# Layer 1 scores and the experts' third tiles placed in different parts of the matmul array

### What does this kernel compute?

```python
# layer 0 experts: 8 experts, cap = 320 rows each, F = 1024
h = gelu(einsum('ecd,edf->ecf', buf, w1) + b1, exact)
out = einsum('ecf,efd->ecd', h, w2) + b2
# layer 1 attention: 16 heads of width 16, causal
scores = (q_rotated @ k_rotated) / sqrt(16), masked to the lower triangle
attn = softmax(scores)
attn = attn where attn >= the 13th largest of its row, else 0; renormalised
out = attn @ v, then @ Wo
```

### What does the change do?

The third tile of expert h = 1 goes to partitions 64 to 127 of its bank, and the matmuls of the two third tiles alternate after the four other tiles. VectorE evicts them last. In layer 1 the eight causal blocks are regrouped over the three banks, and in bank q head j writes partition quarter (j + q) mod 4. The score matmuls go block by block in an order that alternates between the banks. The matmul with the values is split by bank, since the heads now lie in another order in each: 20 matmuls of 64 or 128 columns in place of 8 of 128 or 256.

```diff
-        o_psum, o_r = sig("expert_out_psum", 3), sig("expert_out_r", 3)
+        o_psum, o_r = turns("expert_out_psum", 3), turns("expert_out_r", 3)
+        LAST = CAP - 2 * P
...
-                    for t, (s0, n) in enumerate(SLOTS):
+                    for t, (s0, n) in enumerate(SLOTS[0:2]):
...
+                for j in range(FT):
+                    for b in B:
+                        h = b[1]
+                        last = pe.matmul(bank[h][2][LAST * h:LAST * (h + 1), 0:D], hid[h][:, j, 2 * P:CAP], w2[h][:, j, :],
+                                         start=(j == 0), stop=(j == FT - 1))
+                        if j == FT - 1:
+                            last.then_inc(o_psum.sems[h], 1)
...
+                for b in B:
+                    h = b[1]
+                    r = slice(LAST * h, LAST * (h + 1))
+                    dve.wait_ge(*o_psum(b))
+                    dve.tensor_tensor(outr[h][r, 2, :], bank[h][2][r, 0:D], b2[h][r, :], ALU.add).then_inc(o_r.sems[h], 1)
...
-        BANKS = [(7, 6, 0), (5, 4, 3), (2, 1)]
+        BANKS = [(7, 6), (5, 4), (3, 2, 1, 0)]
+
+
+        def quarter(j, q):
+            return (j + q) % GH
...
-                    for (o, n), k in zip(SPAN, BLOCK):
+                    for k in (7, 5, 3, 6, 4, 2, 1, 0):
+                        o, n = SPAN[BLOCK.index(k)]
+                        q = o // 512
                         for j in range(GH):
-                            r0 = HR * j
-                            last = pe.matmul(bank[h][o // 512][r0:r0 + HR, o % 512:o % 512 + n], qkT[h][r0:r0 + RD, gr, 0, HR * k:HR * (k + 1)],
+                            r0, c0 = HR * j, HR * quarter(j, q)
+                            last = pe.matmul(bank[h][q][c0:c0 + HR, o % 512:o % 512 + n], qkT[h][r0:r0 + RD, gr, 0, HR * k:HR * (k + 1)],
                                              qkT[h][r0:r0 + RD, gr, 1, 0:n], start=False, stop=True, skip_group_check=True)
...
-                    for s in range(TB):
-                        rows = keptT[h][:, s * W1:(W1, W1 + W0)[s]].rearrange("p (k a r) -> p k a r", a=GH, r=HR)
-                        for j in range(GH):
-
-                            last = pe.matmul(bank[h][3][32 * j:32 * j + 32, s * P:S], vals[h][:, s, gr * GH + j, :], rows[:, :, j, :],
-                                             start=(s == 0), stop=(s == TB - 1))
+                    for q, k0, k1 in ((2, 0, 4), (1, 4, 6), (0, 6, 8)):
+
+                        for s in range(TB if k0 >= 4 else 1):
+                            rows = keptT[h][:, s * W1:(W1, W1 + W0)[s]].rearrange("p (k a r) -> p k a r", a=GH, r=HR)
+                            for j in range(GH):
+                                last = pe.matmul(bank[h][3][32 * j:32 * j + 32, HR * k0:HR * k1], vals[h][:, s, gr * GH + j, :],
+                                                 rows[:, k0 - 4 * s:k1 - 4 * s, quarter(j, q), :], start=(s == 0), stop=(s == TB - 1 or k0 < 4))
```

More of the change, by code:

```diff
@@ L1173, in store @@
                 sp.dma_start(expert_rows[bass.ds(n * CAP, 2 * P), :].rearrange("(t p) d -> p t d", p=P), outr[h][:, 0:2, :]).then_inc(done, 16)
-                sp.dma_start(expert_rows[bass.ds(n * CAP + 2 * P, CAP - 2 * P), :], outr[h][0:CAP - 2 * P, 2, :]).then_inc(done, 16)
+                sp.dma_start(expert_rows[bass.ds(n * CAP + 2 * P, LAST), :], outr[h][LAST * h:LAST * (h + 1), 2, :]).then_inc(done, 16)
             for h in range(2):
@@ L1297, in _ @@
                                              start=(j == 0), stop=(j == FT - 1))
-                        last.then_inc(o_psum.sem, 1)
+                        last.then_inc(o_psum.sems[h], 1)
[5 more added lines that the diff above has]
+                        if j == FT - 1:
+                            last.then_inc(o_psum.sems[h], 1)
                 for b in B:
@@ L1353, in _ @@
                     dve.wait_ge(*out_sent(b, 0))
-                    for t, (s0, n) in enumerate(SLOTS):
+                    for t in range(2):
                         dve.wait_ge(*o_psum(b, t + 1))
-                        dve.tensor_tensor(outr[h][0:n, t, :], bank[h][t][0:n, 0:D], b2[h][0:n, :], ALU.add).then_inc(o_r.sem, 1)
+                        dve.tensor_tensor(outr[h][:, t, :], bank[h][t][:, 0:D], b2[h][:, :], ALU.add).then_inc(o_r.sems[h], 1)
+                for b in B:
[3 more added lines that the diff above has]
+                    dve.tensor_tensor(outr[h][r, 2, :], bank[h][2][r, 0:D], b2[h][r, :], ALU.add).then_inc(o_r.sems[h], 1)
 def layer1(nc, a, g, used):
```

### What did one profiled run look like?

How to read it: one execution, slowest core, us unless ns; L and a number is a source line. 1 busy time by engine, 2 the same in 40 slices (tenths; PEclk the granted TensorE clock), 3 DMA queues, 4 the chain that set the end, 5 groups by cost and what they waited for, 6 DMA issues and landing times. The chain is left out here.

```text
span 1146.5 us, 20019 instructions
## 1 busy us (share of the span) xinstructions
PE 934.3 (81%) x7288; PEld 709.6 (62%) x7288; DVE 756.4 (66%) x2889; ACT 459.8 (40%) x1270; POOL 196.0 (17%) x262
## 2 busy tenths in 40 slices
PE   1988988987977609999983887997789887997778
PEld 1776766776765507677661665765567665765567
DVE  1467687778777513314405897679957897679955
ACT  0234334324324204123201564546636565546635
POOL 3020131131132031001003401121010401120010
PEclk9999988998996759999995899999999899999999
DMA  9011310030000035465401100010000100000000
GB/s 322 8 47 45 136 47 22 17 106 34 1 3 11 1 114 163 152 196 176 126 23 38 38 2 2 1 42 16 2 1 19 38 3 1 1 20 2 1 1 19
DMA packets 42290, 57.22 MB, mean 50 GB/s; under 512 B 7186, under 2 KB 35393, under 8 KB 41936
## 3 DMA queue, kind: packets, MB, share of 16 engines
q1 hardware_dynamic: 28624, 31.78, 8.6%
q0 software_dynamic: 5248, 14.69, 4.0%
q10 hardware_dynamic: 8320, 9.48, 2.5%
HBM read 45.97 MB, written 11.53 MB: 50 GB/s over the span
## 5 line engine op out<-in xcount | busy, mean ns | idle before, releaser
L1823 PE MATMUL bank<-xnT_b,l_expert_w 128*128 128x256 f32 x512 | 114.7, 382 | 3.7 <-ACT xnT_b L1562 3.7
L1823 PEld LDWEIGHTS bank<-xnT_b,l_expert_w 128*128 128x128 f32 x512 | 95.9, 190 | 16.8 <-ACT xnT_b L1562 4.7
L564 ACT ACTIVATE probs<-bank,nmax 128x256 f32<-128x256 f32 x128 | 59.5, 473 | 80.0 <-DVE nmax L1026 80.0
L1599 ACT ACTIVATE exps<-bank,nmax_b 128x256 f32<-128x256 f32 (+7 forms) x256 | 72.9, 396 | 35.0 <-DVE shared L1936 35.0
L1296 PE MATMUL bank<-w,hid 128*128 128x256 f32 (+1 forms) x384 | 85.5, 381 | 0.0
L1775 PE MATMUL bank<-identf,kept 128*128 128x128 f32 x384 | 62.3, 313 | 28.4 <-DVE kept L1949 28.4
L1949 DVE SCALAR_TENSOR_TENSOR kept<-bank,top,exps 128x256 f32<-128x256 f32 (+7 forms) x256 | 73.0, 362 | 10.3 <-ACT exps L1599 7.7
L1296 PEld LDWEIGHTS bank<-w,hid 128*128 128x128 f32 (+1 forms) x384 | 65.2, 172 | 19.8 <-issue 4.2
L1775 PEld LDWEIGHTS bank<-identf,kept 128*128 128x128 f32 x384 | 50.1, 161 | 39.5 <-DVE kept L1949 39.1
L1250 ACT ACTIVATE hid<-bank,b 128x320 f32<-128x320 f32 x64 | 33.7, 527 | 100.2 <-PE bank L1286 100.2
L1936 DVE MATCH_REPLACE8 shared<-top,bank 128x256 f32<-128x256 f32 (+7 forms) x256 | 73.5, 303 | 0.0
(11 more groups left out here) (240 smaller groups left out, 1934.7 us busy)
## 6 DMA issues: line engine op xcount, KB each, us to landing
w<-in_L_ffn_w SPq DMA_DIRECT2D x16, 1024.0 KB, 7.2
src<-in_ctxT SPq DMA_DIRECT2D x8, 512.0 KB, 4.0
patch<-in_ctx POOLq DMA_DIRECT2D x8, 512.0 KB, 5.9
slots<-zeros POOLq DMA_DIRECT2D x8, 320.0 KB, 9.4
l_expert_w<-in_L_ffn_expert_wT ACTq DMA_DIRECT2D x1, 2048.0 KB, 10.2
rows<-slots SPq DMA_DIRECT2D x8, 256.0 KB, 5.6
expert_rows<-outr SPq DMA_DIRECT2D x8, 256.0 KB, 2.2
y_dram<-y SPq DMA_DIRECT2D x8, 256.0 KB, 2.2
```

What stands on the lines that cost most here:

```text
L564: act.activation(probs[h][:, j, :], bank[h][j // 2][:, (j % 2) * S:(j % 2 + 1) * S], ACT.Exp, bias=nmax[h][:, ch, j:j + 1], scale=XD ** -0 ...
L1599: last = act.activation(exps[h][:, o:o + n], bank[h][q][:, o % 512:o % 512 + n], ACT.Exp, bias=nmax[h][:, k:k + 1], scale=RD ** -0.5)
L1823: last = pe.matmul(bank[h][e % 3][:, o * S:(o + 1) * S], g["expert_w"][:, k, e * D + o * P:e * D + (o + 1) * P], xnT[h][:, k * S:(k + 1) * ...
```

### What were the times without the change?

| what | value |
| --- | --- |
| time, median of 3 runs | 1158.63 us (1157.63 to 1158.65) |
| time of the profiled execution | 1148.34 us |
| its span in the profile | 1146.5 us |
| TensorE matmul busy (PE) | 934.3 us, 81% |
| TensorE weight load busy (PEld) | 709.6 us, 62% |
| VectorE busy (DVE) | 756.4 us, 66% |
| ScalarE busy (ACT) | 459.8 us, 40% |
| chain that ended last, by engine | DVE 20%, PE 18%, ACT 4% |

### Faster or slower?

The kernel now needs 1.7% less time.

The kernel takes 1138.18 us (median of 4 runs, 1135.68 to 1140.78), against 1158.13 us for the kernel before: a ratio of 0.9831, 95% interval 0.9806 to 0.9856. The forecast was 1147.0 us, in a range from 1142.0 to 1152.5 us; the kernel is faster than that range.

A forecast was written before the change was run, and what follows sets the result against it. The prediction took TensorE to bound the expert stage and VectorE layer 1's attention. Its terms, -14.4 + 1.7 + 1.0 - 2.4 - 1.2 + 3.6 = -11.7 us, gave 1147.0 us, range 1142.0 to 1152.5 us.

The forecast's parts named there:

- The third expert tiles: Expert stage: two third tiles run side by side in the array's halves, removing one per pair, 4 x 3.60 = 14.4 us.
- a later eviction: Expert stage, end of each pair: one more eviction before the next pair, giving back 4 x 0.42 = 1.7 us.
- 1 us at the end: Expert stage, last pair: its two stores now leave together, giving back about 1 us.
- Layer 1 nets to nothing: Layer 1 attention, bound by VectorE: gains of 2.4 and 1.2 us set against a loss of 3.6 us.
- The first scores: Layer 1, start of a sequence pair: scores on the chain, 2.10 us, get 0.6 us shorter, four times, 2.4 us.
- Earlier exponentials of the first bank: Layer 1: the first bank's exponentials end earlier, saving 1.2 us in all.
- The longer values matmul: Layer 1, end of each sequence pair, twice on the chain: 40 records for 16 take 1.3 us, costing 3.6 us.
- The strongest way to the slower side: Expert stage: alternating third tiles do not overlap, each record waiting for the last; about 1162 us, chance of slower 0.04.

### Why the direction was right and the size too small

**The third expert tiles: right, and the main cause of the gain.** The prediction took one third tile of 3.60 us off each of four pairs, gave back a later eviction and 1 us at the end, and came to 11.7 us, which was also its whole forecast. With this part alone the kernel took 0.9901 of the time before (interval 0.9871 to 0.9930), 11.4 us less; its expert stage fell from 176.8 to 165.3 us. The third tiles' busy time went from 29.3 to 14.7 us with the same 128 records, because the two experts' 64 columns lie in different halves of the array. The idle before the next pair grew from 0.55 to 1.01 us, as priced. In the trace of the whole change the stage gains 9.9 us, since the third of the four pairs ran its first 40 hidden-row records in 12.72 instead of 11.04 us.

**Layer 1 nets to nothing: wrong, and this is the step that failed.** The prediction set 3.6 us of gain (2.4 from the first scores of a sequence pair, 1.2 from earlier exponentials) against 3.6 us of loss (a longer matmul with the values), and put nothing down for the value projection that follows the first scores on the chain. With the layer 1 part alone the kernel took 0.9947 of the time before (interval 0.9914 to 0.9980), and this stage 6.9 us less. The two parts measured alone, 11.4 and 6.1 us, add up to 17.5 us; the whole change gave 1.69% (interval 1.44% to 1.94%), which is 16.7 to 22.5 us of 1158.13. Term by term:

- *The first scores.* "0.6 us less, four times" was a little small: 2.17 to 1.30 us, four times 0.87, or 3.5 us.
- *The value projection behind them*, not in the sum at all. It took 3.68 us at a granted clock of 0.53 in the kernel before, and 1.99 us at 1.00 now: 4 x 1.69 = 6.8 us, on the chain (3.61 us of it in the second pair before), since the second sequence's turns wait behind it on TensorE. With four of eight first blocks left out and nothing else changed (scores 1.40 us, each head still on the tile of its own rows and partitions), the projection also took 1.99 us and layer 1 536.9 us beside 543.5, about as much less as with the layer 1 part alone (536.6). With the first scores lengthened again while the heads stayed turned (2.1 to 2.4 us), the clock fell in two of four pairs and 4.2 us came back. So the shorter first scores bring layer 1's gain, about two thirds of it through the clock of the work behind them. What takes the clock down behind the longer scores stays open. The trace of before showed the price: two projections of one shape in one pair, at 3.68 and 2.00 us.
- *Earlier exponentials of the first bank*, priced at 1.2 us: nothing that shows. With the heads turned but the old grouping of the blocks kept, the kernel gained 5.7 us against 6.1, and from the first scores on layer 1 took 506.2 us, between the 504.9 and 506.4 of the two traces that have the new grouping.
- *The longer values matmul*, priced at 3.6 us by its 40 records: wrong in its reason. At the full clock it takes 0.87 us with 40 records and 0.86 with 16; at a granted clock of 0.50 it takes 1.51 us with either. The loss is there all the same. From the second sequence's first scores to the last values matmul of a pair, the four pairs together take 4.6 us longer in the trace of the whole change and 3.2 us longer with the layer 1 part alone. Of the 4.6 us, 1.9 pass in VectorE's loop, up to the last values matmul but one, so the lower clock there (granted 0.90 instead of 0.97 in a stretch of about 50 us) may not be wholly hidden; 2.7 pass from there to the last one, where one values matmul on the chain takes 1.48 instead of 0.83 us and the work around it slows too. With shorter first scores alone, and 16 records as before, 3.1 us were lost in the same place and that matmul took 1.51 us in three of four pairs: the number of records is not the cause. Why the clock is lower there stays open.

At the start of the four pairs, from the first sequence's scores to the second's, the gain is 3.5 + 6.8 us by these terms, and the timeline shows 10.2 (6.11 instead of 8.67 us in the second pair). With the 4.6 us lost and the 0.9 us gained ahead of the first scores, where the change does nothing, this gives 6.5 us in the trace of the whole change, where the stage shows 6.3; for the layer 1 part alone 10.2 - 3.2 = 7.0 us, where it shows 6.9.

**The strongest way to the slower side,** that alternating records queue behind each other, did not occur: 3.67 us for two tiles.

**The rest of the miss is small and not explained.** The change measured 20.0 us (1158.13 to 1138.18) where 11.7 were forecast; layer 1 is 6 to 7 of the 8.3 us between. The 1 to 2 us left lie inside the interval of the measurement. They may come from the base, since 31 later runs of the kernel before had a median of 1155.43 us; no run shows it.

### What carries over to other kernels?

Before pricing a matmul from its row, look whether the same shape takes two different times in the trace: if so, see what ran ahead of the slow one, since shortening that may speed up what follows. Matmuls that use half the array's columns can be paired across independent work at little cost: here two such tiles took 3.67 us where one took 3.60. Where single runs differ by as much as the effect, compare the stages of two traces; the untouched ones show how well they repeat.

### What did the runs show that was not expected?

TensorE's clock fell behind a stretch in which the engine was busy throughout (2.10 us of scores in 2.10 us), after an idle of 0.85 us; with 1.40 us of scores of the same kind after the same idle it did not fall in any of four pairs. In the three traces with the scores of the kernel before it fell in all twelve pairs, in the three with the heads turned (1.30 to 1.35 us of scores) in none. Length alone does not settle it: the second sequence's first scores, 2.17 us after the same idle, left the clock at 1.00, and the projection behind them took 2.00 us. Nor is it DMA traffic: in the fourth pair 0.53 was granted at a DMA share of 0.02. What decides it is not shown. The Trainium skill, TensorE: Matmul & The Clock Gate, Part 1, says that the throttled state is the default and that activity releases it; that sentence alone would not lead one to expect this place, where the engine was busy throughout and 0.53 was granted behind the longer stretch of such small matmuls, 1.00 behind the shorter.

Score matmuls of four heads and three banks, 64 records of 32 to 256 columns, fit into 1.30 us; with each head on the tile of its own rows and partitions, one bank after the other, the same 64 took 2.17 us. So scores that had followed one another ran side by side once they lay in different column groups and alternated between the banks; what each of the two does alone was not run.

The time ahead of the expert stage, which nothing here touches, ran from 426.2 to 439.7 us over eight traces, a spread larger than the whole gain of layer 1, while the expert stage and layer 1 of the kernel before repeated within 0.1 us.
